# A message-passing layer on one core: second filter with its weights loaded, neighbour sum on VectorE

## The diff under test

The second filter keeps W2 as the stationary operand and streams `h`, 512 columns at a time, so that features lie on partitions and j along the free axis. Squared adjacency is made by GpSimd on a 128 x 128 tile, written to an HBM buffer, and read back broadcast to 128 partitions, 1 MB per pair of tiles; GpSimd multiplies it by `rf` (1024 elements a tile). VectorE then does one `(filter + b2') * product` for each half from PSUM and sums over j with a `tensor_reduce` of 1024 elements. The split into fp32r parts is gone: the first filter runs in fp32 from 64 partitions, one half of the tile in rows 0 to 63 of the array, the other in rows 64 to 127. The softplus is one ScalarE activation; its table is loaded once a batch, and the table of Exp once a batch, for which the Exp of a whole batch stands together in four activations of 2048 elements. Up to 11 tiles of `h` are kept. The loops over batches are written out instead of run in a device loop, and the path for large z is gone.

Removed: the splits, the second filter with `h` as weights, the sums on TensorE, and the diagonal tile that they read.

```diff
-                    nc.vector.tensor_copy(parts[own_half, n % 2, u, :], gauss[own_half, n % 4, :]).then_inc(high_done, 1)
...
-                for w, first in ((w1_high, True), (w1_low, False)):
...
-                        last = nc.tensor.matmul(z_ps[:, buf, u * HALF:(u + 1) * HALF], w[:, :], parts[:, buf, u, :],
-                                                start=first, stop=not first)
...
-                        last = nc.tensor.matmul(filt_ps[:, u, c * F:(c + 1) * F], h[:, buf, k:k + N], w2_sb[:, :],
-                                                start=True, stop=True)
...
-                        last = nc.tensor.matmul(y_ps[c * ROWS:c * ROWS + row + 1, 0:F],
...
+Z_BUFS = 2
+FILT_BUFS = 3
+H_BUFS = 11
+A_BUFS = 5
+V_BUFS = 3
+
+FIRST_TILES = 5
+Z_AFTER = {0: (5, 6), 1: (7, 8), 2: (9, 10), 4: (11, 12), 6: (13, 14), 7: (15,)}
+NEXT_Z_AFTER = {12: (0, 1), 14: (2,), 15: (3, 4)}
...
+            def load_dist(b, q):
+                if b >= 2:
+                    sp.wait_ge(z_ready, TILES * (b - 1))
                 for u in range(2):
+                    sp.dma_start(gauss[u * M:(u + 1) * M, b % 2, q * QT:(q + 1) * QT, :],
+                                 distances[b, q, u, :, :].partition_broadcast(M)).then_inc(dist_in[b % 2][q], 16)
...
+            def load_a(pair):
+                b, q, k = pair // PAIRS, pair % PAIRS // 2, pair % 2
+                sp.wait_ge(stored[b % 2], 16 * (b // 2 + 1))
+                if pair >= A_BUFS:
+                    sp.wait_ge(v_done, 4 * (pair - A_BUFS + 1))
+                sp.dma_start(prod[:, pair % A_BUFS, :, :, :],
+                             squares[b, q, :, 2 * k:2 * k + 2, :].partition_broadcast(P)).then_inc(a_in[pair % A_BUFS], 16)
...
+                    if PAIRS * b + k + A_BUFS < PAIRS * B:
+                        load_a(PAIRS * b + k + A_BUFS)
+                    if k == 0 and b + 2 < B:
+                        load_x(b + 2)
+                        load_adj(b + 2)
+                    if k == 2 and b + 2 < B:
+                        store_squares(b + 2)
+                    if k == 3 and b > 0:
+                        store_out(b - 1)
+                    if k >= PAIRS - QUARTERS and b + 2 < B:
+                        load_dist(b + 2, k - PAIRS + QUARTERS)
...
+            def square_adj(b):
+                pool.wait_ge(adj_in[b % 2], 16 * (b // 2 + 1))
+                nc.gpsimd.tensor_tensor(adj_sb[:, b % 2, :], adj_sb[:, b % 2, :], adj_sb[:, b % 2, :],
+                                        ALU.mult).then_inc(adj_squared, 1)
...
+            def product(b, t):
+                pair, k = (TILES * b + t) // 2, t % 2
+                pool.wait_ge(a_in[pair % A_BUFS], 16 * (pair // A_BUFS + 1))
+                pool.wait_ge(rf_taken, b + 1)
+                a = prod[:, pair % A_BUFS, :, k, :].rearrange("p u (c j) -> p u c j", c=GROUPS)
+                nc.gpsimd.tensor_tensor(a, a, rf_t[:, b % 2, None, None, :].broadcast_to([P, 2, GROUPS, N]),
+                                        ALU.mult).then_inc(prod_done, 1)
...
+            def messages(b, t):
+                tile = TILES * b + t
+                pair = tile // 2
+                dve.wait_ge(prod_done, tile + 1)
+                if tile >= V_BUFS:
+                    dve.wait_ge(summed, tile - V_BUFS + 1)
                 for u in range(2):
+                    half = 2 * tile + u
+                    dve.wait_ge(filt_ready, half + 1)
+                    nc.vector.scalar_tensor_tensor(out=v[:, tile % V_BUFS, u, :], in0=filt_ps[:, half % FILT_BUFS, :],
+                                                   scalar=b2_less[:, 0:1], in1=prod[:, pair % A_BUFS, u, t % 2, :],
+                                                   op0=ALU.add, op1=ALU.mult).then_inc(v_done, 1)
+
+            def add_up(b, t):
+                tile = TILES * b + t
+                dve.wait_ge(v_done, 2 * tile + 2)
+                if b >= 2 and t == 0:
+                    dve.wait_ge(hidden_ready, b - 1)
+                to = y_t[:, b % 2, :].rearrange("p (c r) -> p r c", c=GROUPS)[:, 2 * t:2 * t + 2, :]
+                nc.vector.tensor_reduce(to, v[:, tile % V_BUFS, :, :].rearrange("p u (c j) -> p u c j", c=GROUPS),
+                                        AX, ALU.add).then_inc(summed, 1)
...
+            def square(b, pair):
+                act.wait_ge(dist_in[b % 2][pair // 2], 32 * (b // 2 + 1))
+                nc.scalar.activation(gauss[:, b % 2, 2 * pair:2 * pair + 2, :], gauss[:, b % 2, 2 * pair:2 * pair + 2, :],
+                                     ACT.Square, bias=offs_col[:, 0:1]).then_inc(sq_done, 1)
+
+            def exponential(b, quad):
+                act.wait_ge(sq_done, PAIRS * b + 2 * quad + 2)
+                nc.scalar.activation(gauss[:, b % 2, 4 * quad:4 * quad + 4, :], gauss[:, b % 2, 4 * quad:4 * quad + 4, :],
+                                     ACT.Exp, scale=COEFF).then_inc(gauss_done, 1)
+
+            def softplus(b, t):
+                tile = TILES * b + t
                 act.wait_ge(z_ready, tile + 1)
+                if tile >= H_BUFS:
+                    act.wait_ge(filt_ready, 2 * (tile - H_BUFS) + 2)
+                nc.scalar.activation(h[:, tile % H_BUFS, :], z_ps[:, tile % Z_BUFS, :], ACT.Softplus,
+                                     bias=b1_col[:, 0:1]).then_inc(h_done, 1)
...
+            for quad in range(QUADS):
+                square(0, 2 * quad)
+                square(0, 2 * quad + 1)
+                exponential(0, quad)
+            for b in range(B):
+                nc.scalar.preload_act_table_set("softplus")
+                for t in range(TILES):
+                    softplus(b, t)
+                    if t == STEP_SOFT_HIDDEN and b > 0:
+                        softplus_hidden(b - 1)
+                    if t % 2 == 1 and b + 1 < B:
+                        square(b + 1, t // 2)
+                if b + 1 < B:
+                    nc.scalar.preload_act_table_set("exp_and_others")
+                    for quad in range(QUADS):
+                        exponential(b + 1, quad)
...
+            def filter1(b, t):
+                tile = TILES * b + t
+                pe.wait_ge(gauss_done, QUADS * b + t // 4 + 1)
+                if tile >= Z_BUFS:
+                    pe.wait_ge(h_done, tile - Z_BUFS + 1)
+                for u in range(2):
+                    last = nc.tensor.matmul(z_ps[:, tile % Z_BUFS, u * HALF:(u + 1) * HALF], w1_sb[u * M:(u + 1) * M, :],
+                                            gauss[u * M:(u + 1) * M, b % 2, t, :], start=True, stop=True)
                 last.then_inc(z_ready, 1)
...
+            def filter2(b, t):
+                tile = TILES * b + t
+                pe.wait_ge(h_done, tile + 1)
                 for u in range(2):
+                    half = 2 * tile + u
+                    if half >= FILT_BUFS:
+                        pe.wait_ge(v_done, half - FILT_BUFS + 1)
+                    nc.tensor.matmul(filt_ps[:, half % FILT_BUFS, :], w2_sb[:, :],
+                                     h[:, tile % H_BUFS, u * HALF:(u + 1) * HALF],
+                                     start=True, stop=True).then_inc(filt_ready, 1)
...
+            for b in range(B):
                 for n in range(TILES):
+                    filter2(b, n)
+                    if n in Z_AFTER:
+                        for t in Z_AFTER[n]:
+                            filter1(b, t)
+                    if n in NEXT_Z_AFTER and b + 1 < B:
+                        for t in NEXT_Z_AFTER[n]:
+                            filter1(b + 1, t)
```

More of the change, by code:

```diff
@@ L42 @@
 PAIRS = TILES // 2
+QUADS = TILES // 4
 CUTOFF = 5.0
@@ L79, in gnn_kernel, with sb @@
     with ctx:
-        def sb(name, shape, dt=fp32):
-            return ctx.enter_context(nc.sbuf_tensor(name, shape, dt))
+        def sb(name, shape):
+            return ctx.enter_context(nc.sbuf_tensor(name, shape, fp32))
         def ps(name, shape):
@@ new lines, in gnn_kernel @@
+        v = sb("v", [P, V_BUFS, 2, HALF])
+        squares = nc.dram_tensor("squares", (B, QUARTERS, 2, QT, HALF), fp32, kind="Internal").ap()
+        z_ps = ps("z_ps", [P, Z_BUFS, 2 * HALF])
+        filt_ps = ps("filt_ps", [P, FILT_BUFS, HALF])
+        slot_ps = ps("slot_ps", [P, 4, P])
+        hidden_ps, out_ps, x_ps, rf_ps = (slot_ps[:, k, :] for k in range(4))
+        weights_in = sem("weights_in")
+        x_in = [sem(f"x_in_{k}") for k in range(2)]
+        adj_in = [sem(f"adj_in_{k}") for k in range(2)]
@@ L160, in gnn_kernel @@
+        adj_squared = sem("adj_squared")
+        stored = [sem(f"stored_{k}") for k in range(2)]
+        dist_in = [[sem(f"dist_in_{k}_{q}") for q in range(QUARTERS)] for k in range(2)]
+        a_in = [sem(f"a_in_{k}") for k in range(A_BUFS)]
+        ones_set = sem("ones_set")
+        sums_ready = sem("sums_ready")
+        sum_taken = sem("sum_taken")
+        b2_done = sem("b2_done")
         sq_done = sem("sq_done")
         gauss_done = sem("gauss_done")
-        high_done = sem("high_done")
```

(129 more changed lines are left out.)

464 lines of the change are left out of this document (69 added, 395 removed).

## The program it belongs to

```python
h = jnp.maximum(_layernorm(x, axis=-1), 0.0)          # [64, 128, 128]
# r = h, e = A = adj; all float32; ssp(x) = softplus(x) - ln 2
g = jnp.exp(coeff * (e[:, :, :, None] - offsets) ** 2)          # 64 offsets
h = ssp(jnp.einsum('bijg,fg->bijf', g, W1) + b1)                # first filter
Wf = jnp.einsum('bijf,gf->bijg', h, W2) + b2                    # second filter
rf = jnp.einsum('bjd,fd->bjf', r, Wa)
y = jnp.einsum('bjf,bijf->bif', rf, Wf * A[..., None] ** 2)     # sum over neighbours j
y = ssp(jnp.einsum('bif,df->bid', y, Wd1) + bd1)
out = x + jnp.einsum('bid,ed->bie', y, Wd2) + bd2
```

## Where the time went without the edit

| | before |
|---|---|
| median time of 3 runs | 3498.06 us (3497.56 to 3498.95) |
| span of the profiled execution | 3495.5 us |
| mean granted TensorE clock | 0.999 of full speed |
| PE / PEld busy | 3472.2 us (99%) / 3050.4 us (87%) |
| ACT busy | 3178.2 us (91%) |
| DVE busy | 3090.5 us (88%) |
| POOL busy | 1539.8 us (44%) |
| DMA | 283.99 MB, mean 81 GB/s, packets 35.8% of 16 engines' span |

### Profiler output for the unedited kernel

The page is one execution under the profiler, slowest core; times in us unless marked ns, Lnnn a source line. Parts: engine busy times, 40 slices in busy tenths (PEclk is TensorE's granted clock), DMA queues, the critical chain, the costliest instruction groups (busy, mean ns, idle before and its releaser), DMA issues.

```text
span 3495.5 us, 105411 instructions
## 1 busy us (share of the span) xinstructions
PE 3472.2 (99%) x37522; PEld 3050.4 (87%) x37522; DVE 3090.5 (88%) x5920; ACT 3178.2 (91%) x3209; POOL 1539.8 (44%) x1487
## 2 busy tenths in 40 slices
PE   8999999999999999999999999999999999999999
PEld 6888888888888888888888888888888888888887
DVE  7888888888888888888888888888888888888888
ACT  8999999999999999999999999999999999999998
POOL 4444444444444444444444444444444444444443
PEclk9999999999999999999999999999999999999999
DMA  5333333343333333333333333333333333333331
GB/s 132 76 75 89 87 76 76 78 91 82 75 81 83 87 76 75 89 85 77 76 77 91 83 75 79 83 89 76 75 89 84 79 76 76 89 86 75 77 84 42
DMA packets 69372, 283.99 MB, mean 81 GB/s; under 512 B 11376, under 2 KB 36208, under 8 KB 36336
## 3 DMA queue, kind: packets, MB, share of 16 engines
q1 hardware_dynamic: 69360, 283.85, 35.8%
HBM read 279.61 MB, written 4.19 MB: 81 GB/s over the span
## 4 chain that ended last, share of the span: by engine, by line
PE 99%; DVE 0%; DMA 0%; issue 0%; SPq 0%; POOL 0%; DVEq 0%; ACT 0%
PE filt_ps L601 53%; PE z_ps L589 27%; PE y_ps L621 15%; PE slot_ps L642 1%; PE slot_ps L631 1%; PE slot_ps L638 1%; PE y_ps L612 1%; PE slot_ps L628 0%; PE slot_ps L635 0%; DMA weights_sb<-weights 0%; DVE parts L400 0%; POOL parts L270 0%; DVE xn L327 0%; SPq L205 0%; DVE parts L406 0%
## 5 line engine op out<-in xcount | busy, mean ns | idle before, releaser
L270 POOL TENSOR_TENSOR parts<-gauss,parts 64x512 fp32r<-64x512 f32 x1027 | 1330.3, 1295 | 1724.3 <-DVE parts L400 1724.3
L601 PEld LDWEIGHTS filt_ps<-weights_sb,h 128*128 128x128 f32 x16384 | 1954.9, 192 | 85.6 <-issue 40.7
L601 PE MATMUL filt_ps<-weights_sb,h 128*128 128x128 f32 x16384 | 2014.4, 276 | 1.4 <-DVE rf L336 0.7
L518 ACT ACTIVATE soft<-z_ps,weights_sb 128x1024 f32<-128x1024 f32 x1025 | 1140.2, 1112 | 285.0 <-PE z_ps L589 268.8
L420 DVE TENSOR_TENSOR msg<-filt_ps,rf 128x512 f32<-128x512 f32 x2048 | 1342.8, 687 | 47.8 <-PE filt_ps L601 12.8
L555 ACT ACTIVATE h<-soft 128x1024 f32<-128x1024 f32 x1024 | 1077.5, 1052 | 12.2
L400 DVE CAST parts<-gauss 64x512 fp32r<-64x512 f32 x2054 | 864.0, 421 | 66.5 <-issue 18.1
L406 DVE TENSOR_TENSOR parts<-gauss,parts 64x512 fp32r<-64x512 f32 x1027 | 709.3, 691 | 32.1
L589 PE MATMUL z_ps<-parts,w_high 128*128 128x512 f32 x2052 | 731.1, 437 | 2.9 <-DVE parts L406 2.1
L589 PE MATMUL z_ps<-parts,w_low 128*128 128x512 f32 x2052 | 643.4, 395 | 0.0
L506 ACT ACTIVATE sq<-dist_wide,weights_sb 128x1024 f32<-128x1024 f32 x515 | 587.7, 1141 | 8.5 <-DMA weights_sb<-weights 8.0
(11 more groups left out here) (50 smaller groups left out, 513.3 us busy)
## 6 DMA issues: line engine op xcount, KB each, us to landing
dist_wide<-distances SPq DMA_DIRECT2D x516, 512.0 KB, 6.2
x_sb<-x_t SPq DMA_DIRECT2D x65, 64.0 KB, 1.8
adj_sb<-adj_t SPq DMA_DIRECT2D x65, 64.0 KB, 1.8
out_t<-out_sb SPq DMA_DIRECT2D x64, 64.0 KB, 1.6
weights_sb<-weights SPq DMA_DIRECT2D x1, 545.5 KB, 6.8
```

The lines of the kernel that those rows point to most:

```text
L270: nc.gpsimd.tensor_tensor(parts[0:M, buf, 1, :], gauss[M:2 * M, n % 4, :], parts[M:2 * M, buf, 1, :].bitcast(fp32), ALU.subtract).then_inc ...
L518: nc.scalar.activation(soft[:, buf, :], z_ps[:, buf, :], ACT.Exp, bias=b1_col[:, 0:1]).then_inc(exp_done, 1)
L601: last = nc.tensor.matmul(filt_ps[:, u, c * F:(c + 1) * F], h[:, buf, k:k + N], w2_sb[:, :], start=True, stop=True)
```

## Timing with the edit

Run time went up by 14.7%.

The changed kernel took 4010.24 us (median of 4 runs, 3996.7 to 4027.17) against 3497.81 us: a ratio of 1.1465, 95% interval 1.1434 to 1.1496. It is 14.6% slower, where 3120 us was forecast.

A forecast was written before the change was run, and what follows sets the result against it. Five resources were put at 37 to 45 us a batch, TensorE highest at 45; with 4 us for uneven order the forecast took 48.5 us a batch, 64 batches 3104, with start and end 3120 us, 8 in 10 between 2800 and 3470.

The forecast's parts named there:

- five resources thus stand between 37 and 45 us: Whole kernel, per batch: TensorE 45 us, VectorE 44, GpSimd about 42, transfers about 40, ScalarE about 37.
- 4 us were added for the few half-tiles between TensorE and VectorE: Per batch: only three half-tiles of buffer and two first-filter tiles behind a second filter starve VectorE early, 4 us.
- GpSimd's 42 us: GpSimd's products per batch: twice the 512 elements that took 1295 ns, at most 2.6 us a tile, about 42 us.
- the transfers' 40 us: Loads per batch: 12.8 MB, 54 us at 236 GB/s, expected faster to 128 partitions, about 40 us.
- The sum itself: Whole kernel: 48.5 us a batch, 64 batches 3104 us, with start and end 3120 us.
- the uneven order: First filter on TensorE: two of its tiles behind a second filter starve VectorE early in each batch, within the 4 us added.
- start and end: Outside the 64 batches: takes the forecast from 3104 to 3120 us.
- Operations sized from the rows of before: VectorE, GpSimd and ScalarE: times from the earlier profile's operations give 44, about 42 and about 37 us a batch.
- The rival that was named: First filter on TensorE: row halves don't overlap, 1.7 us a tile, about 3750 us; slower outcome given 0.16.

## Afterwards

### Why the prediction was wrong

The main cause: GpSimd, which works in program order, stands before its fourth product of every batch and waits for the 64 KB adjacency tile of the batch two ahead. SyncE starts that load late and behind eight loads of 512 KB, so that it lands 15.1 us after its start; GpSimd idles 1483.7 us in all, VectorE runs out of products and waits 866.4 us for them (13.8 us a batch), and TensorE and ScalarE stop behind it. With that one load asked for five of the batch's eight pair steps earlier, all else equal, the kernel takes 3118.11 us instead of 4010.24; with the load left as late as it was but the squaring moved behind GpSimd's 15th product, 3117.18 us. So the change as made is 14.6% slower than before, and the same change with one load moved is 10.9% faster.

- **The step that failed** was "five resources thus stand between 37 and 45 us", to which 4 us were added for the few half-tiles between TensorE and VectorE. It took GpSimd's 42 us and the transfers' 40 us as work that runs freely, looked for coupling only where TensorE hands over to VectorE, and so put GpSimd's wait for its small load at nothing. It cost (4010.24 - 3118.11) / 64 = 13.9 us a batch. The diff shows this other coupling: a wait on a load in the midst of GpSimd's products, and that load's place in SyncE's list, just after a burst of 4 MB.
- **The sum itself** was 48.5 us a batch, 3120 us in all. With the wait gone the kernel takes 48.7 us a batch. Its terms were off in opposite directions: with the bulk loads left out as well, TensorE works 46.4 us a batch, not 45, it is idle for 1.1 us, not 4, by the uneven order, and start and end take some 60 us (3099.59 - 64 x 47.47), not 16. Besides, 45 and 4 make 49 and not 48.5. That the total is right is thus in part luck; that TensorE stays the limit was argued and is shown, for leaving out 260 MB of loads on top of the early load brings only 3099.59 us.
- **Operations sized from the rows of before** held: VectorE 2806.5 us / 64 = 43.9 us a batch (44 said), GpSimd 38.4 (42 said, as an upper bound: 1024 elements took 2363 ns where 512 had taken 1295), ScalarE 35.6 (37 said).
- **Transfers**: 40 us a batch was said, from the hope that loads to 128 partitions run faster. The queue's packets filled 73.7% of 62.4 us, 46 us. They set no pace by volume (the 260 MB just named are worth 0.6%): they set it by order, through one small load.
- **The rival that was named**, that the two halves of the first filter don't overlap on the array, was wrong as a mechanism: two tiles took 1.92 us in the changed kernel (2033.97 to 2035.89), where eight passes one after another, at 0.43 us each, would take 3.4, and with the load early and both halves put on the same rows the kernel goes from 3118.11 to 3959.49 us. It was priced at 3750 us, 200 too low, and its true price lies within 51 us of the 4010 measured: from the time alone it would have passed for the cause. What tells them apart is the trace: TensorE is busy 78% in the changed kernel and 97% in the one without overlap.
- **The clock** fell to 0.891 of full speed on average, with about one stretch a batch at 0.50. That is a consequence: with the wait gone, and nothing done about the clock, it is 0.998. TensorE's work took 146 us longer with it (busy 3124.2 us against 2978.6); how much of the 892 us this added to the wait was not separated.
- **How the wait divides**: with the bulk loads left out and the small load where it was, GpSimd's wait is 790.9 us and the time 3313.59 us. Of the changed kernel's 23 us a batch about 8 are thus the late start, 5 the load's own way and 10 the queue ahead of it. What VectorE loses is only what exceeds the products that GpSimd has in hand: 219.2 us for GpSimd's wait of 790.9, 866.4 for 1483.7. A squaring put after the sixth product gave 3686.42 us, in between; it was expected between 3430 and 3500. VectorE's waits for GpSimd fell by 462 us, near the 510 counted, though they now stood before the row scale that the squaring delays; what was missed is that VectorE's wait for TensorE grew by 154 us.

### What to carry to other kernels

When a change gives an engine both the bulk work and a small step that waits on a load, look where that load stands in the issuing engine's list and what is queued ahead of it, and compare its arrival with the work that the waiting engine has already handed on; sums of busy time cannot show this. The reading that finds it is idle time in front of a cheap instruction with many microseconds to its load's landing, and the test is to move the load or the step by itself. When the sums of all engines stand as close together as here (37 to 45 us a batch), price one missed wait per batch in the upper end of the range.

### What the runs showed of the hardware

- A 64 KB load took 15.1 us from start to landing (median) behind 512 KB loads in one queue, 9.5 us on a queue of its own started by ScalarE while those loads ran, and 4.8 us when they were left out. The Trainium skill, "DMA: Bandwidth & Descriptors", section "Issuing engines are not separate DMA queues", says that transfers of all issuing engines run on the same 16 engines and interleave, and that starting them from several engines saves only the sequencer's time; the 9.5 us, twice the 4.8, agree with the first, but not with the second, for the queue of its own took 5.6 us off the landing.
- VectorE's normalisation of 128 elements a partition took 2310 ns in the changed kernel, 347 ns before, and lasts as long as the GpSimd product (2363 ns) that starts at the same moment: 2064.15 to 2066.53 beside a product that starts at 2064.09. With the early load its mean is 950 ns: 17 of the 64 run while no product does, and 16 of these take 0.33 or 0.34 us, while most of those that fall into a running product end about 0.1 us after it. The Trainium skill, "SBUF — State Buffer", section "SBUF: two separate sides", describes a pair of ports that VectorE in some modes and GpSimd hold in turn for a whole instruction; this trace agrees. The products from PSUM (745 ns) and the sums (1210 ns) showed no such stretch (732 to 753 and 1201 to 1219 ns in the changed kernel).
- The first filter's four passes a tile, two on each 64-row half, took 1.06 us from start to start of the next group when one tile stood alone and 1.92 us for two tiles in a row. A pass of 512 columns cost 430 ns ((4.55 - 1.12) / 8, from runs of ten passes and of two), so halves that overlap fully would take 0.86 and 1.72. The same 0.2 us stands in runs of the second filter, which have no second half: eight passes took 3.63 us and four 1.91, where the passes make 3.44 and 1.72. By these starts it belongs to a change from one filter to the other, whatever the length of the run, an estimate.
- After a pause of some 13 us TensorE's granted clock stood at 0.50 and stayed there for the first stretch of work: eight passes of the first filter took 3.79 us, and 1.99 us once the clock was back.
